# Dividing the last column half three to one, and reordering the last chains on VectorE

## What was changed

The second half of the last layer's columns is cut after three of its four tiles of each chunk instead of after two, so `second` has 384 columns of each chunk and `third` 128. On VectorE, residual, centre, variance and gamma of `third` now stand ahead of the beta of `second`; then come scale and beta of `third`, the result of `second` and the result of `third`. Up to its scale, `second` stands where it did.

```diff
-    CUT = TC // 2
+    CUT = TC - 1
     PARTS = [(n % 2, 0, TC) for n in range(2 * L + 1)] + [(1, 0, CUT), (1, CUT, TC)]
...
             first_at = layer_beta(first, first_at)
             variance(second)
             layer_result(first, first_at)
-            layer_result(second, layer_beta(second, layer_scale(second, layer_gamma(second))))
+            second_at = layer_scale(second, layer_gamma(second))
             layer_centre(third, layer_residual(third, biased[1]))
             own_variance(third)
-            layer_result(third, layer_scale_beta(third, layer_gamma(third)))
+            third_at = layer_gamma(third)
+            second_at = layer_beta(second, second_at)
+            third_at = layer_scale_beta(third, third_at)
+            layer_result(second, second_at)
+            layer_result(third, third_at)
```

## What the kernel has to compute

```python
def _L0_gnn_ref(x, W, U, w_scale):
    Ws = 0.5 * (W + jnp.swapaxes(W, -1, -2))
    K = Ws * jax.nn.sigmoid(U @ U.T)[None, :, :]
    d = jax.lax.rsqrt(jnp.maximum(K.sum(axis=-1), EPS))
    return w_scale * jnp.einsum('bnm,bmc->bnc', K * d[:, :, None] * d[:, None, :], x)

def _L1_gnn_ref(X, adj, W, b, gamma, beta):
    h = X
    for l in range(3):
        hw = jnp.einsum('bnd,de->bne', h, W[l])
        y = jnp.einsum('bji,bjd->bid', adj, hw) + b[l] + h
        mu = jnp.mean(y, axis=-1, keepdims=True)
        var = jnp.mean(jnp.square(y - mu), axis=-1, keepdims=True)
        h = jax.nn.relu((y - mu) * jax.lax.rsqrt(var + EPS) * gamma[l] + beta[l])
    return h

# x: 8 x 2048 x 64, adj: 8 x 2048 x 2048, all float32
h = jnp.maximum(_layernorm(x), 0.0)
x = x + _L0_gnn_ref(h, adj, U, w_scale)
h = jnp.maximum(_layernorm(x), 0.0)
return x + _L1_gnn_ref(h, adj, W, b, gamma, beta)
```

## The kernel as it stood

| | |
|---|---|
| time, median of 3 runs (us) | 179.84 (179.71 to 180.91) |
| profiled execution's own time (us) | 179.73 |
| its span (us) | 178.0 |
| PE busy | 153.8 us, 86% |
| DVE busy | 101.9 us, 57% |
| ACT busy | 66.0 us, 37% |
| chain that ended last | PE 64%, ACT 13%, DVE 10%, issue 8% |

### One profiled run, no edit

The page is one execution under the profiler, slowest core; times in us unless marked ns, Lnnn a source line. Parts: engine busy times, 40 slices in busy tenths (PEclk is TensorE's granted clock), DMA queues, the critical chain, the costliest instruction groups (busy, mean ns, idle before and its releaser), DMA issues.

```text
span 178.0 us, 3109 instructions; the slowest of 8 cores (176.8 to 178.0 us)
## 1 busy us (share of the span) xinstructions
PE 153.8 (86%) x848; PEld 70.4 (40%) x848; DVE 101.9 (57%) x380; ACT 66.0 (37%) x222; POOL 18.0 (10%) x28
## 2 busy tenths in 40 slices
PE   0272699989999999999999999999999999999920
PEld 0150235564455543543333433333343435356610
DVE  1856969989889995376500471660057175007864
ACT  0556629999699987531201021200110120012110
POOL 2052101111115235300000000000000000000000
PEclk9999999999999999999999999999999999999985
DMA  3999999999999974999990000000000000000111
GB/s 52 284 321 324 312 335 350 306 340 295 311 319 323 281 88 53 340 355 319 337 356 38 2 0 4 0 0 0 0 0 0 4 0 0 0 4 2 46 42 29
DMA packets 12064, 27.46 MB, mean 154 GB/s; under 512 B 1808, under 2 KB 5136, under 8 KB 12048
## 3 DMA queue, kind: packets, MB, share of 16 engines
q1 hardware_dynamic: 12048, 27.27, 49.9%
HBM read 26.74 MB, written 0.52 MB: 153 GB/s over the span
## 4 chain that ended last, share of the span: by engine, by line
PE 64%; ACT 13%; DVE 10%; issue 8%; DMA 2%; DVEq 1%; POOL 0%; ACTq 0%; POOLq 0%
PE acc L427 43%; ACT gates L492 5%; ACT adjacency L502 5%; PE acc L388 4%; PE gates L427 4%; PE acc L391 4%; PE turned L409 4%; PE gates L361 2%; DVE k_upper L646 2%; PE turned L372 2%; DMA adjacency<-U 2%; DVE k_upper L636 1%; DVE x_residual L699 1%; ACT adjacency L533 1%; ACT L533 1%
## 5 line engine op out<-in xcount | busy, mean ns | idle before, releaser
L427 PE MATMUL acc<-adjacency,k_upper 128*64 128x512 f32 (+1 forms) x384 | 77.1, 558 | 0.1
L427 PEld LDWEIGHTS acc<-adjacency,k_upper 128*64 128x64 f32 x384 | 27.0, 137 | 45.9 <-issue 43.3
L735 DVE SCALAR_TENSOR_TENSOR k_upper<-turned,k_upper 128x64 f32<-128x64 f32 x48 | 7.5, 220 | 43.6 <-PE turned L409 43.6
L646 DVE SCALAR_TENSOR_TENSOR k_upper<-k_upper,gates 128x512 f32<-128x512 f32 (+3 forms) x40 | 23.5, 603 | 1.9 <-ACT gates L492 0.8
L391 PE MATMUL acc<-k_upper,degree_h 128*64 128x512 f32 (+3 forms) x80 | 23.3, 584 | 0.8 <-ACT degree_h L520 0.6
L492 ACT ACTIVATE gates<-gates 128x512 f32<-128x512 f32 (+3 forms) x40 | 20.3, 526 | 8.2 <-PE gates L361 8.1
L502 ACT ACTIVATE adjacency<-turned 128x256 f32<-128x256 f32 (+1 forms) x64 | 23.0, 381 | 0.1
L636 DVE TENSOR_TENSOR k_upper<-k_upper,adjacency 128x512 f32<-128x512 f32 (+3 forms) x37 | 21.2, 600 | 0.0
L510 ACT ACTIVATE product_out<-acc 128x512 f32<-128x512 f32 (+1 forms) x8 | 4.5, 566 | 43.6 <-PE acc L427 43.5
L388 PE MATMUL acc<-adjacency,degree_h 128*64 128x512 f32 (+3 forms) x72 | 19.3, 530 | 1.0 <-ACT degree_h L520 0.9
L372 PE MATMUL turned<-ident,k_upper 128*128 128x128 f32 x120 | 18.6, 279 | 0.7 <-DVE k_upper L646 0.7
(11 more groups left out here) (69 smaller groups left out, 111.4 us busy)
## 6 DMA issues: line engine op xcount, KB each, us to landing
adjacency<-upper SPq DMA_DIRECT2D x10, 512.0 KB, 13.2
k_upper<-upper SPq DMA_DIRECT2D x10, 512.0 KB, 15.6
adjacency<-lower SPq DMA_DIRECT2D x8, 512.0 KB, 13.7
adjacency<-upper SPq DMA_DIRECT2D x2, 448.0 KB, 12.7
k_upper<-upper SPq DMA_DIRECT2D x2, 448.0 KB, 14.7
adjacency<-lower SPq DMA_DIRECT2D x2, 448.0 KB, 10.4
adjacency<-upper SPq DMA_DIRECT2D x2, 384.0 KB, 14.7
k_upper<-upper SPq DMA_DIRECT2D x2, 384.0 KB, 16.0
```

Source lines behind the costliest of these rows:

```text
L427: m = nc.tensor.matmul(acc_of(n)[a * C:(a + 1) * C, :], h[l][:, j * C:(j + 1) * C], Wt[:, j, c * CH + k0 * P:c * CH + k1 * P], start=(j == ...
L646: nc.vector.scalar_tensor_tensor(out=Kt[:, at:at + n], in0=Kt[:, at:at + n], scalar=1.0, in1=gates[:, u % GATES, 0:n], op0=ALU.mult, op1=A ...
L735: add = nc.vector.scalar_tensor_tensor(out=dst[:, i, :], in0=y_of(n)[:, t, :], scalar=1.0, in1=src[:, t * C:(t + 1) * C], op0=ALU.mult, op ...
```

## Timing with the edit

Change in run time: +0.45%.

The changed kernel takes 180.66 us (179.97 to 181.74, 20 runs) against 179.91 us for the kernel before in the same 20 rounds. The ratio is 1.0045, 95% interval 1.003 to 1.006: some 0.8 us slower, where 1.0 us was predicted.

A forecast was written before the change was run, and what follows sets the result against it. The prediction took VectorE to set the end: its list lasts to 173.0 us (before 171.23), the third chain to 176.8 (before 175.77), stores perhaps 0.1 later. The sum, 1.0 us more on 179.84, gave 180.8 us, range 179.7 to 182.0.

The forecast's parts named there:

- The second part ends 3.4 us later: On TensorE, the second part's 64 matmul records at 384 columns add some 3.4 us, ending near 165.3 instead of 161.9.
- Its first residual near 167.4: On VectorE, the second part's first residual starts near 167.4 us instead of 164.11, after a weights step of six records.
- VectorE can't make that up, its list lasts until 173.0: VectorE's operations ahead of the third residual last until about 173.0 us; before, it reached that residual at 171.23.
- TensorE's third part is off the path, ready near 171.8: TensorE ends near 170.7 us, has the third part ready near 171.8, and VectorE sets the end.
- the estimated 0.07: TensorE's time in us for a 128-column record, estimated from the weights step, where load and pass take 0.145.
- The third chain then takes 3.8 us (173.0 to 176.8): On VectorE, third's own steps 2.4 us, second's beta and result 0.55 each, some waits; end about 176.8 against 175.77.
- The stores add perhaps 0.1 us: At the kernel's end, stores close as before, perhaps 0.1 us later since two now end together.
- +1.77, -0.74 and +0.1: Forecast changes in us: start of VectorE's last chain (173.0, before 171.23), that chain's length, and the closing stores.
- The strongest way to the other side: Second part leaves TensorE sooner; VectorE's list, idle 1.33 us and some waits gone, ends 0.6 us earlier: 179.2 us.
- The other warning: On TensorE, weight loads hold 128-column records to 0.11 us, TensorE ends near 173.5, time near 182.4 us.

## Afterwards

### Why the prediction was right, and where its terms were off

The main cause of the 0.8 us is that the wider second part makes both the second and the first part leave TensorE later. In the changed kernel the second part's first residual on VectorE starts at 167.20 us instead of 164.11, VectorE's list ahead of the third part then ends only at 172.79, and the last chain starts there instead of at 171.23. With five of the second part's sixteen steps left out and the third part padded, so that the first two parts left early while widths, order and stores stayed those of the changed kernel, VectorE was through that list 2.2 us sooner, the time was 180.12 us beside 180.06 for the kernel before, and the stretch from a weights step in the layer before to the end of the span fell from 49.81 to 49.08 us, against 49.09 before the change.

The steps of the prediction, one by one:

- **The second part ends 3.4 us later.** It ended near 165.45 us instead of 161.91, 3.5 us later, and 3.4 without the 0.12 us by which the whole trace stands later. A record of 384 columns took 0.164 us (20 of them from 162.00 to 165.28); interpolating between 512 and 256 columns was enough.
- **Its first residual near 167.4.** Measured 167.20, or 167.08 without the 0.12 us.
- **VectorE can't make that up, its list lasts until 173.0.** Measured 172.79, or 172.67 without the 0.12 us. The reason given was that scale, beta and result of the first part stand behind the second's residual in program order. They did slide along with it, but this order can have cost little: VectorE was through with the first part's gamma at 166.67 and idled only the 0.53 us until 167.20, so in any other order it could have done no more than that much ahead of the residual. The larger reason the prediction left out. TensorE does half of the second part ahead of the rest of the first, so the wider second part delays the first as well. The first part's weights step starts 2.34 us later, counted from the weights step in the layer before, and its first residual starts at 162.55 us instead of 160.06. So the first part's whole chain on VectorE came 2.4 us later by itself. No run here moves the first part alone. VectorE's operations at the new widths took 0.55 us (384 columns) and 0.29 us (128), as the slope between 256 and 512 said. The Trainium skill, page "VectorE: DVE Perf Modes", section on the TRN2 errata, gives a float32 tensor-tensor add of N elements (N + 151)/0.96 ns, which makes 557 and 291 ns by estimate. The trace agrees: 558 ns for the scale at 384, 293 ns for gamma at 128, both of them multiplications.
- **TensorE's third part is off the path, ready near 171.8.** It was ready at 172.06, and VectorE came to it only at 172.79, so it was off the path, but the way there was wrong twice. TensorE was faster, 0.059 us for a record of 128 columns instead of the estimated 0.07, and ended at 170.08 instead of 170.7. Then ScalarE took the part only at 171.08, because in its order the root of the second part comes first and that root waited for VectorE's variance until 170.88. The prediction didn't see this second wait. It cost nothing: with the copy moved ahead of the root the third part was ready at 171.08 us, and VectorE took it up as late as before. The Trainium skill, page "TensorE: Matmul & The Clock Gate", section on the array of sub-arrays, says that ScalarE and VectorE take their queues strictly in order. The trace agrees: the copy, ready at 170.08, waited for the root of 170.88.
- **The third chain then takes 3.8 us (173.0 to 176.8).** It took 3.55 us (172.79 to 176.34), 0.25 us less, and that it came so near was luck, since two terms were off in opposite ways. The third's own steps were put at 2.4 us, with some 0.3 more for waits; with the cut alone, where nothing of the second part stands among them, they took 3.07 with their waits. The second's beta and result were put at 0.55 each; the two lengthened the chain from 3.07 to 3.55, by 0.48 together, because they slid into the pauses between dependent operations of the third. A trace with the new order alone shows the same: the two, 0.42 us each there, together moved the end of the last result by 0.21 us (47.08 against 46.87 us from the same weights step).
- **The stores add perhaps 0.1 us.** This term was too small: from the last result's end to the span's end it was 178.8 - 176.34 = 2.46 us, against 2.23 before. The two last stores are issued back to back and the last one starts 0.36 us after its result instead of 0.07. With the cut alone, where the last store goes out by itself, it was 2.05.

The terms by the trace, counted from the same weights step on each side: start of the last chain 43.77 - 42.33 = +1.44 us, the chain 3.55 - 4.54 = -0.99 us, behind the last result +0.23 us, in all +0.68; the eight cores have a median of +0.72. The prediction's terms were +1.77, -0.74 and +0.1. They add up to 1.13, which it gave as 1.0: 0.33 us too much on the start of the last chain, 0.25 too much on the chain and 0.13 too little on the stores.

The strongest way to the other side asked for a second part that leaves sooner, and it left when forecast. The other warning, that loads of weights hold a record of 128 columns to 0.11 us and the time goes to 182.4 us, did not come true: 52 records went through in 3.06 us.

Of the two halves of the change, the cut is what costs. Alone it took 181.28 us where the changed kernel took 180.77 on the same chip (on another 180.74, where the kernel before took 180.06), and the stretch from the weights step in the layer before to the end was 1.1 us longer than before in both of its traces. The order gives 0.3 to 0.4 us of that stretch back, but only beside the cut: with the old cut VectorE had idle time ahead of the third part, the second's beta and result had stood in it for nothing, and moving them behind it lengthened that stretch by 0.52 us (the time, 180.36 us against 180.06 on that chip, doesn't show it clear of its interval).

### What to carry to other kernels

Cutting the last piece smaller shortens the chain behind it, but it makes the piece ahead of it wider and later, and with it every piece whose steps are interleaved with that one (the first part here, 2.3 us later). Before such a cut, add up what the in-order engine still has to do between the earlier piece's arrival and the last one's. When the idle time there (1.33 us here) is less than the delay of the earlier piece (its first operation came 3.0 us later here) and its extra width, less what was moved out of the list, that engine becomes the limit, and here the shorter chain paid back only part of it, 1.0 of 1.4 us. Work moved into the gaps of a dependent chain was cheap here (0.48 us for two operations of 0.55), but where the engine had been idle anyway it had been free.

### What the runs showed of the hardware that was not expected

Loads of weights did not limit narrow float32 passes here: a record took 0.219 us at 512 columns, 0.112 at 256 and 0.059 at 128, still nearly in proportion to its columns. In the third part of the changed kernel 52 loads stand in 2.82 us:

```profile
167.02 2.82 PEld L427 LDWEIGHTS gates<-adjacency,k_upper 128*64 128x64 f32 x52
```

At the profile's mean of 137 ns for one load they add up to 7.1 us, so two or three were under way at a time. The prediction's 0.07 had been taken from a weights step whose loads are twice as wide (128x128, 191 ns, against 128x64).

A store's time follows its size only weakly at this scale: by the view of DMA issues, 64 KB took 1.8 us from issue to landing, 192 KB 2.1 and 256 KB 2.0 in the changed kernel, and 128 KB 1.9 before; over all traces with the new cut 256 KB took 0.2 to 0.6 us more than 64 KB. About as much came from SyncE at the end, which took about 0.4 us to issue one store, so that of two results close together the last one waited some 0.3 us longer.
